# A feed-forward layer moved into the opening block, and the starts of two later layers moved into the ends of the layers before them

### Which function is being tuned?

```python
x = x + attention_L0(layernorm(x), ctx, ctx)             # 8 heads, float32
x = x + ffn_L0(layernorm(x))                             # gelu(x@g)*(x@u) @ l, operands cast to e4m3, hidden 1024
x = x + attention_L1(layernorm(x), ctx)                  # 16 heads, q, k, v and the weights quantised to 8 bits
x = x + ffn_L1(layernorm(x))                             # rows quantised to 8 bits, ternary weights, Hadamard rotation
x = x + attention_L2(layernorm(x), ctx, mask)            # softmax(x ctx' / 16) ctx
x = x + ffn_L2(layernorm(x))                             # weights: packed 4-bit codes x one scale per block of 32
...
low = W_packed & 15                                      # the decoding that ffn_L2 needs
high = W_packed >> 4 & 15
idx = stack([low, high], axis=-1).reshape(N, -1)
vals = NVFP4_LUT[idx] * scales
```

### What does the change do?

ffn0 becomes part of the opening: both halves run as one sequence of 16 steps, with the second half's transposes after step 2 and the first half's down projection among steps 9 to 12. The quantising of the second half of the keys moves from VectorE to GpSimd. The first half's norm and quantising of ffn1 are done on VectorE in attention1, ahead of the last tile's scaling. ffn1's end takes in the first half's norm of attention2 and the decoding of the first matrix. ScalarE takes the codes of a word apart, byte by byte, during ffn1's tiles 0 to 5, and VectorE decodes a matrix in three operations instead of five.

```diff
+                kt, part, inverse, scale = key_views(1)                  # opening, GpSimd
+                nc.gpsimd.tensor_tensor(kt, kt, inverse, ALU.mult).then_inc(s_second, 1)
...
+                turn_norm(0)                                             # opening, TensorE
+                pe.wait_ge(s_added[0], KD)
+                for step in range(STEPS):
+                    gate_up(step)
+                    if step == TURN_SECOND:
+                        turn_norm(1)
+                    if DOWN_FIRST <= step < DOWN_FIRST + HT:
+                        down(0, step - DOWN_FIRST)
+                for j in range(HT):
+                    down(1, j)
...
                 quantised_keys(0)                                        # opening, VectorE
                 shifted(0)
-                quantised_keys(1)
                 shifted(1)
...
+                f_stats(0)
                 result(1)
+                f_normal(0)
                 add(1)
+                f_stats(1)
+                turned_cast(0)
+                f_normal(1)
+                for step in range(STEPS):
+                    half, f = divmod(step, NF)
+                    dve.wait_ge(s_gelu, step + 1)
...
+                    nc.vector.tensor_tensor(f_hf[:, step % 2, :], f_g[:, step % 2, :], bank[6 + step % 2][:, :], ALU.mult).then_inc(s_hf, 1)
+                    dve.wait_ge(s_hf, step + 1)
+                    nc.vector.tensor_scalar(f_h[:, half, f, :], f_hf[:, step % 2, :], 240.0, -240.0, ALU.min, ALU.max,
+                                            saturate=False).then_inc(s_h, 1)
...
                 out_copy(NT - 2)                                         # attention1, ScalarE
+                following.norms[0].scalar(nc, act, m.eps)
                 out_copy(NT - 1)
...
+                dve.wait_ge(s_x, HT)                                     # attention1, VectorE
+                following.stats(dve, 0)
                 add(NT - 2)
+                following.normal(dve, 0)
+                following.scales(dve, 0)
+                for j in range(HT):
+                    following.quantised(dve, j)
                 scale_out(NT - 1)
                 add(NT - 1)
...
                         silu(j + 1)                                      # ffn1, ScalarE
+                    if j < 6:
+                        for c in range(2):
+                            following.byte(j // 2, j % 2, c)
...
+                dve.wait_ge(s_x, HT)                                     # ffn1, VectorE
+                following.norm.vector_stats(nc, dve, m.x_all)
                 hidden_quantised(NT - 1)
                 dve.wait_ge(s_scale, NT)
+                nc.vector.tensor_scalar(m.scales[:, :, :], m.scales[:, :, :], 4.0, None, ALU.mult).then_inc(following.s_scales, 1)
+                for j in range(NT - DOWN_LAG + 1, NT - 1):
                     residual(j)
+                following.decode(dve, 0)
+                following.norm.vector_rstd(nc, dve)
+                for j in range(HT):
+                    following.norm.vector_xn(nc, m.x_all, j)
+                residual(NT - 1)
...
+    def byte(self, g, b, c):                                             # 1024 codes of matrix g
+        part = slice(c * self.NI // 2, (c + 1) * self.NI // 2)
+        low = self.m.packed[:, g, part].bitcast(U8).rearrange("p (n four) -> p n four", four=4)[:, :, 0]
+        out = self.codes[:, g, part].bitcast(U8).rearrange("p (n two) -> p n two", two=2)[:, :, b]
+        if b:
+            ins = self.nc.scalar.activation(out, low, ACT.Identity, bias=self.m.rounding[:, 2:3], scale=1.0 / 16.0)
+        else:
+            ins = self.nc.scalar.copy(out, low)
+        ins.then_inc(self.s_codes, 1)
...
+        nc.vector.tensor_scalar(self.shifted, codes, 3, 0x38383838, ALU.logical_shift_left, ALU.bitwise_and).then_inc(self.s_decode, 1)
+        nc.vector.tensor_scalar(codes, codes, 4, 0x80808080 - 2 ** 32, ALU.logical_shift_left, ALU.bitwise_and).then_inc(self.s_decode, 1)
+        nc.vector.tensor_tensor(codes, codes, self.shifted, ALU.bitwise_or).then_inc(self.s_done, 1)
...
-                    link(nc.vector.tensor_scalar(src, src, 0x00FF00FF, None, ALU.bitwise_and))       # attention2, before
-                    link(nc.vector.scalar_tensor_tensor(both, src, 4, src, ALU.logical_shift_left, ALU.bitwise_or))
-                    link(nc.vector.tensor_scalar(src, both, 3, 0x38383838, ALU.logical_shift_left, ALU.bitwise_and))
-                    link(nc.vector.tensor_scalar(both, both, 4, SIGNS, ALU.logical_shift_left, ALU.bitwise_and))
-                    link(nc.vector.tensor_tensor(both, both, src, ALU.bitwise_or))
```

More of the change, by code:

```diff
@@ L177, in opening @@
         norms = [Norm(nc, ctx, sems, f"a0_{half}", xn[:, half * HT:(half + 1) * HT, :]) for half in range(HALVES)]
+        NF = F0 // P
+        STEPS = HALVES * NF
+        TURN_SECOND, DOWN_FIRST, COPY_FIRST, ADD_FIRST = 2, 9, (12, 14), (13, 15)
+        f_norms = [Norm(nc, ctx, sems, f"f0_{half}", k_f[:, half * HT:(half + 1) * HT, :]) for half in range(HALVES)]
+        f_xT = sb("f0_xT", [P, HALVES, KD, HTOK], FP8)
+        of_values = m.ffn0_raw[:, NT * D:2 * NT * D].bitcast(BF16)
+        f_g = of_values[:, 0:2 * HTOK].rearrange("p (i n) -> p i n", i=2)
+        f_hf = of_values[:, 2 * HTOK:4 * HTOK].rearrange("p (i n) -> p i n", i=2)
+        f_y = of_values[:, 4 * HTOK:].rearrange("p (h j n) -> p h j n", h=HALVES, j=HT)
+        f_h = probs[:, 0, :, :].rearrange("p r n -> p (r n)").bitcast(FP8).rearrange("p (h f n) -> p h f n", h=HALVES, f=NF)
+        s_fT = two("f0_xT_psum")
+        s_fT_sb = two("f0_xT_sbuf")
+        s_gu = sems("f0_gate_up")
+        s_gelu = sems("f0_gelu")
+        s_hf = sems("f0_hidden")
+        s_h = sems("f0_hidden_fp8")
+        s_fy = two("f0_y")
+        s_fy_sb = two("f0_y_bf16")
+        s_fx = sems("f0_x")
+        s_w1T = sems("f0_w1T")
+        s_codes = sems("f0_load_ffn2")
+        TURNED, SUMS = ((4, 5), (0, 1)), (2, 0)
         s_load = {n: sems(f"p_load_{n}") for n in ("ident", "had", "w0", "wkv", "small", "bq", "later", "w1", "mask")}
@@ L184, in opening @@
         s_small = sems("p_small")
+        s_nibble = sems("p_nibble_bias")
         s_ctxT = sems("p_ctxT_psum")
@@ L228, in opening, with key_views @@
         Q_BANK, K_BANK, V_BANK, S_BANK = (4, 0), (6, 2), (0, 4), (4, 0)
+        def key_views(half):
+            tiles = slice(half * HT, (half + 1) * HT)
+            kt = k_f[:, tiles, :].rearrange("p t (h n) -> p (t h) n", n=N1)
+            part = [k_parts[:, :, :, half, i * N1:(i + 1) * N1].rearrange("p t h n -> p (t h) n") for i in range(3)]
+            inverse, scale = (a[:, tiles, :].rearrange("p t h -> p (t h)").unsqueeze(2).broadcast_to([P, HT * H1, N1])
+                              for a in (k_inv, k_scale))
+            return kt, part, inverse, scale
         with nc.Block() as block:
@@ L267, in _ @@
                     sp.dma_start_transpose(m.v1[:, :, c * P:(c + 1) * P], v_int[:, c, :]).then_inc(s_vT, 16)
+                sp.wait_ge(s_o[0], 1)
+                sp.wait_ge(s_v, 4)
+                for g in range(3):
+                    sp.wait_ge(s_ternary, g + 1)
+                    sp.dma_start_transpose(m.w1T[:, g * KD * F1:(g + 1) * KD * F1].rearrange("p (t n) -> p t n", n=P),
+                                           m.ternary[:, g, :]).then_inc(s_w1T, 16)
+                sp.wait_ge(s_o[1], 1)
+                sp.wait_ge(s_y[1], 1)
+                for g, name in enumerate(("gate", "up", "down")):
+                    n = D // 2 if g < 2 else F2 // 2
+                    sp.dma_start(m.packed[:, g, :].rearrange("p (t n) -> p t n", n=n),
+                                 d[f"L2_ffn_{name}_W_packed"].rearrange("(t p) n -> p t n", p=P)).then_inc(s_codes, 16)
+                    n = D // 32 if g < 2 else F2 // 32
+                    sp.dma_start(m.scales[:, g, :].rearrange("p (t n) -> p t n", n=n),
+                                 d[f"L2_ffn_{name}_scales"].rearrange("(t p) n -> p t n", p=P)).then_inc(s_codes, 16)
+                sp.wait_ge(s_w1T, 48)
+                sp.wait_ge(s_codes, 16 * 6)
                 sp.wait_ge(s_load["had"], 16)
@@ L296, in _ @@
                                allow_small_or_imprecise_dtypes=True).then_inc(s_small, 1)
+                pool.wait_ge(s_kinv, 1)
+                pool.wait_ge(s_small, 7)
+                kt, part, inverse, scale = key_views(1)
+                nc.gpsimd.tensor_tensor(kt, kt, inverse, ALU.mult).then_inc(s_second, 1)
+                pool.wait_ge(s_second, 1)
+                nc.gpsimd.tensor_scalar(kt, kt, ROUND, ROUND, ALU.add, ALU.subtract).then_inc(s_second, 1)
+                pool.wait_ge(s_second, 2)
+                nc.gpsimd.tensor_tensor(kt, kt, scale, ALU.mult).then_inc(s_second, 1)
+                pool.wait_ge(s_second, 3)
+                for i in range(2):
+                    nc.gpsimd.tensor_copy(part[i], kt).then_inc(s_second, 1)
```

(205 more changed lines are left out.)

66 lines of the change are left out of this document (31 added, 35 removed).

### What did one profiled run look like?

How to read it: one execution, slowest core, us unless ns; L and a number is a source line. 1 busy time by engine, 2 the same in 40 slices (tenths; PEclk the granted TensorE clock), 3 DMA queues, 4 the chain that set the end, 5 groups by cost and what they waited for, 6 DMA issues and landing times. The chain is left out here.

```text
span 980.1 us, 15424 instructions
## 1 busy us (share of the span) xinstructions
PE 742.5 (76%) x5679; PEld 490.5 (50%) x5679; DVE 733.7 (75%) x1297; ACT 505.9 (52%) x781; POOL 269.6 (28%) x341
## 2 busy tenths in 40 slices
PE   5956655677777655984549999973888868899997
PEld 4743321333333233763437888860222224788886
DVE  5894658999999947986976664449788864887776
ACT  1574337888787844553444544334455554233332
POOL 2000017766776640001000000015577860000000
PEclk9976875555555556995778999995799987999999
DMA  9364415654465620110000005936310002111101
GB/s 317 105 108 65 95 53 97 98 108 91 93 105 101 108 55 12 33 38 17 0 1 1 1 1 123 110 29 157 71 35 2 3 18 65 33 49 49 49 17 43
DMA packets 150075, 62.67 MB, mean 64 GB/s; under 512 B 118896, under 2 KB 145648, under 8 KB 150000
## 3 DMA queue, kind: packets, MB, share of 16 engines
q1 hardware_dynamic: 148784, 61.39, 30.8%
q10 hardware_dynamic: 1216, 0.30, 0.1%
HBM read 26.67 MB, written 7.41 MB: 35 GB/s over the span
## 5 line engine op out<-in xcount | busy, mean ns | idle before, releaser
L936 ACT ACTIVATE a_probs_pair<-banks,a_bias,a_qscale 128x1024 uint8<-128x1024 f32 x128 | 154.4, 1208 | 41.2 <-DVE a_bias L983 35.1
L979 DVE TENSOR_REDUCE a_top<-banks 128x1 f32<-128x1024 f32 x128 | 155.6, 1216 | 10.8 <-PE banks L835 10.8
L819 POOL CAST a_probsT<-a_probs_pairT 128x1024 bf16<-128x1024 uint8 x128 | 128.3, 1040 | 56.4 <-DMA a_probs_pairT<-a_probs_pair 29.1
L835 PE MATMUL banks<-kT,a_qT 48*128 48x512 bf16 x256 | 77.5, 605 | 56.8 <-ACT a_probs_pair L936 53.6
L1997 ACT ACTIVATE a_e<-banks 128x1024 f32<-128x1024 f32 x64 | 65.0, 1023 | 48.8 <-PE banks L1930 47.5
L1853 POOL TENSOR_TENSOR w2T<-a_e 128x512 f32<-128x512 f32 x64 | 80.4, 1273 | 27.6 <-ACT a_e L1997 27.6
L2046 DVE TENSOR_REDUCE a_negtop<-banks 128x4 bf16<-128x1024 f32 x64 | 75.6, 1212 | 15.4 <-PE banks L1918 15.4
L835 PEld LDWEIGHTS banks<-kT,a_qT 48*128 48x128 bf16 x256 | 13.4, 101 | 92.8 <-ACT a_probs_pair L936 83.6
L846 PEld LDWEIGHTS banks<-v,a_probsT 128*128 128x128 bf16 x1024 | 35.4, 105 | 45.0 <-issue 23.0
L2291 DVE SCALAR_TENSOR_TENSOR x<-banks,f_comb,x 128x256 f32<-128x256 f32 x128 | 55.5, 477 | 0.2 <-PE banks L2178 0.2
L2147 PE MATMUL banks<-f_xT_high,f_w_high 128*128 128x512 f32 x136 | 54.0, 397 | 0.0
(11 more groups left out here) (302 smaller groups left out, 1842.5 us busy)
## 6 DMA issues: line engine op xcount, KB each, us to landing
f_w_raw<-in_L_ffn_experts_gate_up SPq DMA_DIRECT2D x16, 256.0 KB, 2.7
k_parts_dram<-a_kop SPq DMA_DIRECT2D x4, 768.0 KB, 10.8
a_kop<-k_parts_dram SPq DMA_DIRECT2D x2, 1536.0 KB, 23.4
q_parts_dram<-a_parts SPq DMA_DIRECT2D x32, 96.0 KB, 2.2
w2T<-q_parts_dram SPq DMA_DIRECT2D x16, 192.0 KB, 3.7
w2T<-in_L_ffn_w_gating SPq DMA_DIRECT2D x2, 1024.0 KB
f_w_raw<-in_L_ffn_experts_down SPq DMA_DIRECT2D x16, 128.0 KB, 2.6
x<-in_x SPq DMA_DIRECT2D x2, 512.0 KB, 5.0
```

The costliest lines, as they stand in the source:

```text
L819: nc.gpsimd.tensor_copy(aT[:, k % NV, e_, :, :].rearrange("p c q -> p (c q)"), twoT[:, k % NA, :, :].rearrange("p c q -> p (c q)").bitcast(U8)
L835: mm = nc.tensor.matmul(bank[2 * (u % NS) + c][:, :], qT[rows, j % 2, h, :], m.kT[rows, h, :], start=True, stop=True)
L936: nc.scalar.activation(two[:, k % NA, :].bitcast(U8).rearrange("p (n two) -> p n two", two=2)[:, :, u % 2], m.two_banks[u % NS][:, :], ACT ...
L979: nc.vector.tensor_reduce(top[:, at], m.two_banks[u % NS][:, :], X, ALU.max, negate=True).then_inc(s_top, 1)
```

### How fast was the old version?

| what | value |
|---|---|
| runs of the kernel | 983.43 us, 981.4 us, 983.59 us |
| the profiled execution | 981.88 us, its span 980.1 us |
| busy share of the span | PE 76%, DVE 75%, ACT 52%, POOL 28% |
| mean granted TensorE clock | 0.793 |
| opening: last add of attention L0 starts | 83.35 us |
| ffn0: first norm 85.38 us, last add | 132.13 us |
| attention1: first norm 133.91 us, last add | 366.10 us |
| ffn1: first norm 366.84 us, last add | 450.84 us |
| attention2: first norm 452.53 us; ffn2's first norm | 508.29 us |

### Did it help?

New time over old: 0.9696, so faster.

The changed kernel took 952.08 us (median of four runs, 948.79 to 956.15) against 982.41 us before: a ratio of 0.9696, 95% interval 0.9643 to 0.9749. The profiled execution took 948.79 us, the shortest of the four; its span is 947.0 us.

A forecast was written before the change was run, and what follows sets the result against it. The prediction took the kernel to be latency-bound at the seams, one engine preparing while the rest wait. Its terms, 18 + 6 - 1.5 + 10 = 32.5 us gained, gave 951 us, between 944 and 962.

The forecast's parts named there:

- Opening and ffn0: Start through ffn0's last add: second key half off VectorE and earlier gate products end it at 115 against 132.8, 18 us gained.
- Attention1 into ffn1: Seam of attention1 and ffn1: attention1 ends 2.3 us later, but first gate matmuls come at 370 instead of 375.88, 6 us gained.
- ffn1's tiles: In ffn1: two ScalarE pieces of about 1.05 us meet 1.86 us idle; 0.25 us in each of six tiles, 1.5 us lost.
- ffn1's end and attention2: ffn1's end 0.9 us later, first score operation at 460.5 instead of 467.89, later decodings nearly 4 us shorter: 10 us gained.
- What TensorE would keep: In attention2: TensorE's transposes, partly at half clock, keep about 1 us of the gain.
- The way to be slower that the forecast named: GpSimd's keys hold back the opening, down projection stalls every step, byte pieces cost 4 us each: 990 us; slower given 0.02.

### Why the total was right, and not all of its terms

The forecast was 951 us, between 944 and 962; measured were 952.08 us against 982.41. The main cause is the joined opening: with the opening and ffn0 put back as they were, and all else changed, the kernel took 969.78 us, against 952.46 for the changed kernel and 982.12 for the one before on the same chip. So 17.3 of 29.7 us come with the opening. In the two traces attention1 starts 19.3 us earlier. Of that, 5.9 us are made up to attention L0's last add, 4.4 us between that add and the first gate products, because the norm is done early, and 9.5 us in ffn0 itself: it takes 32.4 us from its first gate products to the end of its last add instead of 41.8, since the second half's norm no longer waits for the first half's last add.

**Opening and ffn0, forecast 18 us: right, 19.3 us in the traces.** The opening's last add was put at 80 and ended at 78.17; the last step's hidden tile was put near 110 and was done at 106.4; the end at 115 was 113.1. The down projection among the steps was put at 3 us and cost 2: four steps took 1.74 us each instead of 1.23. The move of a key half to GpSimd was given 4 us of its 7.8 because ScalarE's order would keep the rest. The size came out and the reason did not, which is luck: VectorE is busy for 39 of the 40 us from 30 to 70, so ScalarE did not hold it there. What took the rest is contention. Beside GpSimd VectorE's half of the keys took 14.4 us instead of 7.9; of these 6.5 us, a wait of 3.1 us for TensorE hid nearly half. With that work back on VectorE attention1 started 4.2 us later than in the changed kernel and the whole took 957.62 us, 5.2 us more than 952.46. The page "SBUF — State Buffer" of the Trainium skill, section "SBUF: two separate sides", says that GpSimd shares a port pair with those VectorE operations that run in a 2-port mode or read two inputs from SBUF, and that whichever starts first has it for its whole instruction while the other is blocked. The trace agrees in part: one scalar operation took 2.31 us instead of 0.69 and ended 0.55 us after the GpSimd operation of 2.97 us beside it; but the next GpSimd operation, of 4.05 us, had a cast of 0.69 us, no longer than alone, wholly inside it.

**Attention1 into ffn1, forecast 6 us gained: wrong, 0.9 us.** This is the step that failed: the work was priced at 6.5 us with nothing beside it, and the order of ScalarE at ffn1's head was left out. From the next-to-last add to the first gated activation it took 22.21 us before, 21.34 after, and 22.14 with the norm and quantising put back at the head of ffn1, a kernel of 952.63 us, which the times cannot tell from the changed one. Two waits ate the gain. First, the work put into 4.2 us of idle time was counted as 6.5 us from rows where VectorE had ffn1's head to itself. In attention1's tail GpSimd casts probabilities at the same time, and the four norm operations took 4.06 us instead of 1.38: from the next-to-last add to the last it took 13.70 us, 4.9 us more than before instead of the forecast 2.3. With the scaling ahead of that work the four operations took 1.38 us and the stretch 11.56 us, and the first gated activation came 2.15 us sooner. Second, the quantised rows were ready when ffn1 began, but ScalarE first computed a square root for the other half's norm, which waits for VectorE's statistics, and then four small operations, before it copied the transposed rows. With the root behind that copy the stretch from the last add to the gated activation fell from 7.64 to 5.57 us. The 0.9 us measured and these two make 5.1 of the 6 us, if they add up; no run had both.

**ffn1's tiles, forecast 1.5 us lost: too much, 0.35 us.** Two byte pieces of 1.98 us together (2.18 for the upper codes) start as the activation ends and meet an idle time of 1.86 us. The rounding behind them starts 0.20 to 0.55 us after the reciprocal starts instead of 0.20. Only one tile is longer for it, 6.81 us instead of 6.46; the later ones still take 7.15 us each. Each instruction starts about 0.1 us before the end of the one ahead (the pieces at 371.14 take 2.18 us and the rounding starts at 373.22), which the sum of durations did not count.

**ffn1's end and attention2, forecast 10 us: near, 11.2 us.** The end of ffn1 was to be delayed by 0.9 us; from the last tile's reciprocal to the last add it took 7.65 us instead of 6.93, so 0.7. The first score operation comes 9.7 instead of 17.1 us after the last add, 7.3 us sooner, and from it to ffn2's first norm it takes 35.8 instead of 40.4 us, 4.6 us less. The two decodings, which lost two of five operations each, are 4.0 us of that; the wait at the block's end is 0.6 us shorter. What TensorE would keep was put at 1 us: VectorE waits 2.15 us for the first scores, which it did not before. Ahead of that wait four norm operations took 2.41 us instead of 1.38, again with GpSimd at work beside them, on the mask; how much of the wait comes from there is not shown. No run undid this part alone; it is read from the traces, which after ffn2's first norm differ by 0.2 us.

That the total came out is partly luck, as the errors cancel. The traces differ by 33.1 us, the forecast by 32.5: it had 5.1 us too much at the seam, against too little by 1.3 in the opening, 0.6 in attention1's tiles, 2.8 in ffn1's tiles and 1.2 in attention2; the last stages give back 0.2. Of the 2.8 us, 1.7 are one tile in which TensorE's clock rose sooner. In a second trace of the changed kernel it rose later; that one differs from the kernel before by 28.3 us. The way to be slower that the forecast named did not come: GpSimd's keys were done at 49.06 us, and their transposes started at 49.09 instead of 54.17; the byte pieces took about 1.0 to 1.1 us each, not 4.

### What carries over to other kernels?

Price work that is moved beside GpSimd by rows in which GpSimd runs, not by rows of the same operation alone: here four operations of 1.38 us together took 4.06 us in their new place. When work is moved across a layer's edge, read on to the first operation that uses it, and look for what stands ahead of it in each engine's order; the ready rows here waited for a root that they didn't need. Put the piece that others wait for (the scaling) ahead of the filling, even if the filling then ends the block: here the last add came 2.1 us sooner.

### What did the runs show of the hardware that was not expected?

Two traces of the identical changed kernel differ by 4.8 us in span (947.0 and 951.8), and 2.9 us of it lie in ffn1. The windows at its head, with the columns PE, PEld, DVE, ACT and POOL busy, granted clock, DMA share and GB/s, first for the shorter execution:

```profile
359.00:366.00 7.00, 5.12 (x30) 3.76 (x28) 5.78 (x16) 4.65 (x8) 0.00 (x0) 0.97 0.04 9
366.00:380.00 14.00, 13.30 (x69) 10.26 (x70) 11.72 (x20) 12.20 (x16) 0.00 (x0) 1.00 0.17 33
```

and for the longer one:

```profile
360.00:369.00 9.00, 7.12 (x24) 4.79 (x25) 6.26 (x16) 4.19 (x8) 0.00 (x0) 0.57 0.10 22
369.00:384.00 15.00, 14.28 (x73) 10.80 (x72) 11.82 (x20) 12.90 (x16) 0.00 (x0) 1.00 0.12 22
```

TensorE comes out of attention1 at a granted clock of 0.50 (1.2 GHz) in both and begins the same gate products. In one the clock is 0.91 from 359 to 361 us and 1.00 (2.4 GHz) behind that; in the other it is 0.50 up to 366 and 1.00 from 369. The second tile's activation starts 5.34 us after the first in the one and 7.91 us in the other. In the kernel before it was 7.03 us. So a few microseconds of any such comparison hang on when the clock rises, and the 0.6 us that ffn1 seems to have gained are not the change's: that tile alone gives 1.7 us.
